# The order of each engine's work ahead of the first recurrence: quad 0 alone in front, the feed-forward spread behind it

### What does this kernel compute?

```python
xn = layernorm(x)
# attention layer on xn (it norms once more: xh), 16 heads of 64, per step t:
kn   = k_t / max(norm(k_t), 1e-12)
pred = S^T kn;  r = clip(v_t - pred, -1, 1)
S = a_t * S;  S = S + b_t * kn (v_t - kn^T S);  o  = S^T q_t
R = aR_t * R; R = R + g_t * kn (r   - kn^T R);  o += R^T q_t
# a, aR = sigmoid(xh Wa + ba), sigmoid(xh WaR + baR); b, g = sigmoid of small projections
# feed-forward layer on xn
h = silu(xn w1 * s1) * (xn w2 * s2)
h = gelu(h h1 * sh1); h = gelu(h h2 * sh2); f = h w3 * s3
out = x + (o Wo + xn) + f
```

### What does the change do?

Each engine's bodies for k = -3 to -1 are replaced by a written list (on TensorE body 0 as well). Quad 0's stages stand first in it; the feed-forward's units stand between and behind them. On TensorE quad 0's q and R gate go to two other PSUM banks, and so do without the waits for the copies. `beta_gamma` comes after the first feed-forward unit. The far sums and the far half of quad 1 move from GpSimd to VectorE, and quad 0's far half moves in front of the second product of `against_state`. The later bodies stay as they were. The diff, cut to its core:

```diff
+        def far(eng, n):
+            need(eng, "cum", 2 * n + 2)
+            need(eng, "e_k", n)
+            cm = v3(cum[:, :], NM)
+            anchor = cm[:, :, SUB + MID:SUB + MID + 1]
+            eng.tensor_tensor(v3(dk[:, 4 * T:6 * T], NM), cm[:, :, 0:SUB], anchor.to_broadcast([P, NM, SUB]), ALU.subtract)
+            eng.tensor_tensor(v3(dk[:, 6 * T:], NM), anchor, cm[:, :, C - 1:C], ALU.subtract).then_inc(s["dfar"], 1)
+        def far_half(eng, n):
+            need(eng, "e_k", n + 1)
+            need(eng, "kn", n + 1)
+            need(eng, "pr_ps", OPS * (n - 1))
+            need(eng, "kend", n - 1)
+            eng.tensor_tensor(v4(Kt[n % 2][:, :], 2, 8)[:, :, :, SUB:2 * SUB], v4(ek[:, 4 * T:6 * T], 2, 8),
+                              v3(kn[:, :], 8)[:, :, 0:SUB].unsqueeze(1).to_broadcast([P, 2, 8, SUB]), ALU.mult).then_inc(s["kfar"], 1)
...
-            for k in range(-3, LAST + 3):
+            blocks_out(0, 0)
+            blocks_out(0, 1)
+            lanes_in(0)
+            keys_out(0)
+            blocks_out(1, 0)
+            blocks_out(1, 1)
+            lanes_out(0)
+            lanes_in(1)
+            keys_in(0)
+            keys_out(1)
+            for k in range(0, LAST + 3):
                 body(k)
...
-                pe.wait_ge(s["xnT_sb"], 2)
+                pe.wait_ge(s["er_sb"], 1)
                 pe.wait_ge(s["ld_bg"], 16 * 3)
...
+            def q_bank(n):
+                return PR1 if n == 0 else PA1
+            def r_bank(n):
+                return PR0 if n == 0 else PA1
...
-                    ins = pe.matmul(PA1[:, p * T:(p + 1) * T], wcol(n, 0, p), xh(n), start=True, stop=True)
+                    ins = pe.matmul(q_bank(n)[:, p * T:(p + 1) * T], wcol(n, 0, p), xh(n), start=True, stop=True)
...
-                need(pe, "q_sb", n + 1)
+                if n:
+                    need(pe, "q_sb", n + 1)
...
-                need(pe, "er_sb", n + 1)
+                need(pe, ("er_sb" if n else "ea_sb"), n + 1)
...
-                need(pe, "ea_sb", n + 1)
+                if n:
+                    need(pe, "ea_sb", n + 1)
...
-                    ins = pe.matmul(PA1[:, p * T:(p + 1) * T], wcol(n, 3, p), xh(n), start=True, stop=True)
+                    ins = pe.matmul(r_bank(n)[:, p * T:(p + 1) * T], wcol(n, 3, p), xh(n), start=True, stop=True)
...
-                if k == -3:
-                    beta_gamma()
...
+            project_k(0)
+            project_a(0)
+            project_r(0)
+            project_q(0)
+            norms(0)
             first_layer(0)
-            for k in range(-3, LAST + 3):
+            beta_gamma()
+            first_layer(1)
+            project_v(0)
+            project_k(1)
+            project_q(1)
+            for g in range(3):
+                products(0, g)
+            first_layer(2)
+            for g in range(3, OPS):
+                products(0, g)
+            project_a(1)
+            first_layer(3)
+            project_r(1)
+            norms(1)
+            project_v(1)
+            second_layer(0, 0)
+            second_layer(0, 1)
+            project_k(2)
+            second_layer(0, 2)
+            project_q(2)
+            second_layer(0, 3)
+            second_layer(1, 0)
+            products(1, 0)
+            products(1, 1)
+            project_a(2)
+            second_layer(1, 1)
+            products(1, 2)
+            products(1, 3)
+            project_r(2)
+            second_layer(1, 2)
+            products(1, 4)
+            products(1, 5)
+            second_layer(1, 3)
+            norms(2)
+            project_v(2)
+            project_k(3)
+            project_q(3)
+            level0_nx(0, 0)
+            level0_nx(0, 1)
+            project_a(3)
+            level0_zd(0, 0)
+            level0_zd(0, 1)
+            project_r(3)
+            level1_nx(0, 0)
+            level1_nx(0, 1)
+            for k in range(1, LAST + 3):
                 body(k)
...
+            clamp_s(0)
+            clamp_r(0)
+            running_sums(0, 0)
+            running_sums(0, 1)
+            norm_k(0)
+            from_anchors(0)
             gate_clamp(0)
             add_bias()
+            operands_k(0)
+            operands_prev(0)
+            own_half(0)
+            operands_q(0)
+            beta_sigmoid()
+            mask_products(0, 0)
             hidden(0)
+            mask_products(0, 1)
+            mask_products(0, 2)
+            mask_products(0, 3)
+            scale_blocks(0, 0)
+            mask_products(0, 4)
+            mask_products(0, 5)
+            scale_blocks(0, 1)
             gate_clamp(1)
-            for k in range(-3, LAST + 3):
+            clamp_s(1)
+            hidden(1)
+            clamp_r(1)
+            running_sums(1, 0)
+            gate_clamp(2)
+            running_sums(1, 1)
+            norm_k(1)
+            far(dve, 1)
+            from_anchors(1)
+            hidden(2)
+            operands_k(1)
+            operands_prev(1)
+            own_half(1)
+            far_half(dve, 1)
+            operands_q(1)
+            gate_clamp(3)
+            hidden(3)
+            clamp_s(2)
+            mask_products(1, 0)
+            mask_products(1, 1)
+            running_sums(2, 0)
+            clamp_r(2)
+            mask_products(1, 2)
+            mask_products(1, 3)
+            scale_blocks(1, 0)
+            norm_k(2)
+            running_sums(2, 1)
+            mask_products(1, 4)
+            mask_products(1, 5)
+            scale_blocks(1, 1)
+            from_anchors(2)
+            operands_q(2)
+            for k in range(0, LAST + 3):
                 body(k)
-                if k == -3:
-                    hidden(3)
...
-            def far(n):
-                need(pool, "cum", 2 * n + 2)
...
                 pool.tensor_tensor(kv[:, KF_S:KF_R + 1:3], ef, late(kn), ALU.mult).then_inc(s["kf"], 1)
+                if n == 0:
+                    far_half(pool, 0)
                 pool.tensor_tensor(kv[:, QF_S:QF_R + 1:3], ef, late(q), ALU.mult)
...
-            def far_half(n):
...
                 a, b = on(k + 3), on(k + 2)
                 if a:
-                    far(k + 3)
+                    far(pool, k + 3)
                     against_state(k + 3)
-                    far_half(k + 3)
+                    far_half(pool, k + 3)
                 if b:
                     small_inverses(k + 2)
 
...
+            far(pool, 0)
+            against_state(0)
+            against_state(1)
+            small_inverses(0)
+            far(pool, 2)
+            against_state(2)
+            far_half(pool, 2)
+            small_inverses(1)
+            for k in range(0, LAST + 3):
                 body(k)
 
...
-                act.activation(q[:, :], PA1[:, :], ACT.Copy).then_inc(s["q_sb"], 1)
+                act.activation(q[:, :], (PR1 if n == 0 else PA1)[:, :], ACT.Copy).then_inc(s["q_sb"], 1)
...
-                    ins = act.activation(ea[:, (y * 2 + p) * T:(y * 2 + p + 1) * T], PA1[:, p * T:(p + 1) * T], ACT.Exp, scale=-1.0, bias=nba[:, col:col + 1])
+                    ins = act.activation(ea[:, (y * 2 + p) * T:(y * 2 + p + 1) * T], (PR0 if (n, y) == (0, 1) else PA1)[:, p * T:(p + 1) * T], ACT.Exp, scale=-1.0, bias=nba[:, col:col + 1])
...
+            gate(0, 0)
+            squares(0)
+            gate(0, 1)
+            log_decay(0, 0)
+            log_decay(0, 1)
+            norms(0)
+            copy_q(0)
+            from_begin(0)
             gate_exp(0)
+            from_anchor(0)
+            beta_exp()
+            to_anchor(0)
+            gate_inverse(0)
             gate_ln(0)
             gate_sigmoid(0)
-            beta_exp()
-            for k in range(-3, LAST + 3):
+            gate_exp(1)
+            copy_v(0)
+            gate_ln(1)
+            gate_sigmoid(1)
+            copy_q(1)
+            gate(1, 0)
+            squares(1)
+            gate(1, 1)
+            gate_exp(2)
+            log_decay(1, 0)
+            log_decay(1, 1)
+            norms(1)
+            gate_ln(2)
+            gate_sigmoid(2)
+            from_begin(1)
+            gate_exp(3)
+            from_anchor(1)
+            to_end(0)
+            to_anchor(1)
+            gate_inverse(1)
+            gate_ln(3)
+            gate_sigmoid(3)
+            copy_v(1)
+            copy_q(2)
+            gate(2, 0)
+            squares(2)
+            log_decay(2, 0)
+            gate(2, 1)
+            log_decay(2, 1)
+            norms(2)
+            from_begin(2)
+            to_end(1)
+            to_anchor(2)
+            load_functions(GELU_SET)
+            for o in range(HT):
+                gelu(0, o)
+            load_functions(LN_EXP_SET)
+            for k in range(0, LAST + 3):
                 body(k)
```

More of the change, by code:

```diff
@@ L48 @@
 NCONST = 512
[L50 to L53, removed]
+FFN_PLACES = {(LAST - 2, "k"): ("h2", 0), (LAST - 2, "a"): ("h2", 1), (LAST - 2, "r"): ("h2", 2),
```

(38 more changed lines are left out.)

### What does the profiler show before the change?

How to read it: one execution, slowest core, us unless ns; L and a number is a source line. 1 busy time by engine, 2 the same in 40 slices (tenths; PEclk the granted TensorE clock), 3 DMA queues, 4 the chain that set the end, 5 groups by cost and what they waited for, 6 DMA issues and landing times.

```text
span 353.6 us, 14338 instructions; the slowest of 8 cores (347.6 to 353.6 us)
## 1 busy us (share of the span) xinstructions
PE 293.8 (83%) x6184; PEld 233.5 (66%) x6184; DVE 231.8 (66%) x493; ACT 137.4 (39%) x279; POOL 158.7 (45%) x313
## 2 busy tenths in 40 slices
PE   0398769967389879999999979999999999998875
PEld 0254326536276767798788858878876877788765
DVE  0527686678262888599869839986984664336562
ACT  1257746459523443363355334443721300100100
POOL 9000712688927365735737461764656004400000
PEclk9999898999566989999999999999999999999999
DMA  6710000300440523043126633321340323131000
GB/s 165 242 64 0 2 2 3 77 26 2 75 134 2 135 48 105 5 76 102 39 49 133 144 132 63 82 70 32 62 137 2 62 60 94 32 66 30 4 17 17
DMA packets 46126, 22.92 MB, mean 65 GB/s; under 512 B 36208, under 2 KB 42992, under 8 KB 46064
## 3 DMA queue, kind: packets, MB, share of 16 engines
q1 hardware_dynamic: 45472, 21.70, 25.1%
q10 hardware_dynamic: 592, 0.30, 0.5%
HBM read 13.94 MB, written 8.06 MB: 62 GB/s over the span
## 4 chain that ended last, share of the span: by engine, by line
PE 62%; DVE 12%; POOL 8%; DMA 7%; issue 6%; ACT 3%; SPq 2%; ACTq 0%; DVEq 0%; POOLq 0%
PE bank L525 8%; PE bank L429 4%; PE bank L543 4%; POOL lane_x L1260 3%; PE bank L555 3%; POOL lane_t L1257 3%; PE bank L567 3%; PE bank L641 3%; PE bank L579 2%; PE bank L669 2%; PE bank L490 2%; PE bank L705 2%; PE bank L606 2%; DMA xa<-in_x 2%; PE bank L628 2%
## 5 line engine op out<-in xcount | busy, mean ns | idle before, releaser
L1257 POOL TENSOR_TENSOR lane_t<-lane_n,lane_x 128x15 f32<-128x15 f32 (+7 forms) x120 | 36.2, 302 | 50.8 <-DMA lane_n<-n_dram 41.9
L525 PE MATMUL bank<-kq,Kt 64*64 64x64 f32 (+1 forms) x1024 | 44.6, 235 | 1.4 <-DVE AS L996 1.0
L1260 POOL TENSOR_TENSOR lane_x<-lane_x,lane_t 128x15 f32<-128x15 f32 (+7 forms) x120 | 41.2, 344 | 9.4
L525 PEld LDWEIGHTS bank<-kq,Kt 64*64 64x64 f32 x1024 | 39.9, 137 | 7.2 <-issue 7.1
L1214 POOL TENSOR_TENSOR dk<-cum 128x512 f32<-128x512 f32 x8 | 8.6, 1076 | 57.9 <-DVE cum L937 57.9
L1448 ACT ACTIVATE oS<-bank 128x512 f32<-128x512 f32 x8 | 4.8, 598 | 50.8 <-PE bank L693 50.8
L1083 DVE TENSOR_TENSOR yS<-bank,betas 128x128 f32<-128x128 f32 x32 | 9.1, 283 | 22.8 <-PE bank L606 22.6
L1430 ACT ACTIVATE kend<-Kt,ek 128x64 f32<-128x64 f32 x96 | 23.7, 335 | 0.0
L996 DVE COPY_PREDICATED AS<-cst,bank 128x384 f32<-128x384 int32 x32 | 18.6, 583 | 5.6 <-PE bank L525 5.4
L937 DVE TENSOR_TENSOR_SCAN cum<-rst,dk 128x512 f32<-128x512 f32 x16 | 19.6, 1226 | 2.4 <-ACT dk L1379 2.4
L1230 POOL TENSOR_TENSOR KQF<-efull,kn 128x768 f32<-128x768 f32 x8 | 17.6, 2198 | 5.4 <-ACT efull L1404 5.4
(11 more groups left out here) (157 smaller groups left out, 793.1 us busy)
## 6 DMA issues: line engine op xcount, KB each, us to landing
k_dram<-kend SPq DMA_DIRECT2D x8, 384.0 KB, 2.5
kend_in<-k_dram SPq DMA_DIRECT2D x32, 96.0 KB, 2.6
wt<-in_win SPq DMA_DIRECT2D x4, 640.0 KB, 8.6
XF<-x_dram SPq DMA_DIRECT2D x32, 64.0 KB, 2.6
lane_n<-n_dram SPq DMA_DIRECT2D x16, 124.0 KB, 3.0
x_dram<-lane_x SPq DMA_DIRECT2D x16, 124.0 KB, 2.3
hw<-in_h1T SPq DMA_DIRECT2D x1, 1024.0 KB, 14.3
n_dram<-AS SPq DMA_DIRECT2D x32, 32.0 KB, 1.8
```

Of the source, the lines that this page charges most:

```text
L525: ins = pe.matmul(v3(dst[hd[h], o:o + kinds * C], kinds)[:, :, i * SUB:(i + 1) * SUB], Kt[n % 2][hd[h], m * 96 + i * SUB:m * 96 + i * SUB ...
L1257: pool.tensor_tensor(tv, lane_n[:, m * SUB + m + 1:m * SUB + BASE].unsqueeze(2).to_broadcast([L, rows, m + 1]), xv[:, m, 0:m + 1].unsqueez ...
L1260: pool.tensor_tensor(xv[:, m + 1:, 0:m + 1], xv[:, m + 1:, 0:m + 1], tv, ALU.subtract).then_inc(s["lane_step"], 1)
```

### How long did it take before?

| what | value |
|---|---|
| median of 3 runs | 355.29 us (354.51 to 358.38) |
| the profiled execution's own time | 355.39 us |
| its span (slowest core, core 5) | 353.6 us; the 8 cores 347.6 to 353.6 |
| busy share of the span | TensorE 83%, VectorE 66%, ScalarE 39%, GpSimd 45% |
| chain that ended last | TensorE 62%, VectorE 12%, GpSimd 8%, DMA 7%, issue 6% |
| mean granted TensorE clock, core 5 | 0.955 |

### What happened to the run time?

Run time went up by 5.5%.

| | before | after |
|---|---|---|
| median of the runs | 356.45 us (4 runs, 354.51 to 358.38) | 375.77 us (4 runs, 374.22 to 378.77) |
| ratio with its 95% interval | | 1.0552 (1.0493 to 1.0610) |
| span, slowest core of the profile | 353.6 us (core 5) | 372.4 us (core 1) |
| mean granted clock of that core | 0.955 | 0.926 |

A forecast was written before the change was run, and what follows sets the result against it. Quad 0's chain bounds the ramp, then TensorE's list: 78 us plus 2 to 6 of waits, first inverse product at 80 to 84 against 96.28, 12 to 16 us earlier, clock 1 to 2 more: 340 us, between 332 and 348.

The forecast's parts named there:

- quad 0's own chain: Ramp: gate, products, substitution, inverse product set its end; after the change the chain would allow the inverse product at 75.
- TensorE's own list: Ramp after the change: 17 us of norms and about 61 us of work make 78 without any gap.
- The gain on quad 0's side: Ramp: quad 0's gate some 6 us earlier, products at about 35 us instead of 53.76, substitution at about 51 instead of 72.75.
- TensorE's waits in order: TensorE's ramp: in-order waits for v of quad 2 and for the gelu add 2 to 6 us.
- The rival: VectorE and ScalarE hold TensorE at hand-overs, ramp ends at 96, quad 1 delayed: 358 us; chances 0.04 within 1%, 0.03 slower.
- VectorE's far work for quad 1: VectorE in the ramp: quad 1's far sums and far half, some 3 us, lie beside the path.
- The rest shifts with the ramp: Behind the ramp: a pipeline of the same bodies that shifts with the first inverse product, 12 to 16 us earlier.
- The clock: First inversion: a warmer clock, at 0.50 to 0.67 before, gives 1 to 2 us more.

The follow-up runs named there:

- VectorE's order: The changed kernel with only VectorE's clamps of units 1 and 3 and hidden products of units 1 and 2 moved forward in its list: 368.86 us.
- all three edits: The changed kernel with quad 0's substitution and inverses early, VectorE's feed-forward steps forward, ScalarE's copy of quad 2's v and gelu behind quad 2's norms: 361.95 us.

### Why was the prediction wrong?

**What bounds.** The ramp is what lies ahead of quad 0's first inverse product. The prediction said that quad 0's own chain sets its end and that TensorE has slack there, 23.5 us passing from GpSimd's substitution to the first inverse product, which the change would leave alone. The chain was read rightly, but it was one of several that end at that point, and the 23.5 us became 41.7 (76.67 to 118.37). With GpSimd doing quad 0's substitution ahead of quad 1's operands and SyncE sending its inverses ahead of quad 1's blocks, the loads of the inverses went out 35 us earlier than in the changed kernel, and the kernel took 379.6 us against 375.8: no gain from quad 0's chain at all. The prediction also said that after the change TensorE's own list would be the limit, at 78 us against 75 for the chain. That held: TensorE's projection of quad 3's q is the last thing ahead of the first inverse product. What it would have to wait for on the way was wrong.

**The gain on quad 0's side.** Quad 0's gate was to start some 6 us earlier; it started 5.2 us earlier (21.43 against 26.60). Its products were forecast at about 35 us; they came at 38.95, against 53.7 before. The substitution was forecast at 51; it started at 76.67, later than the 72.75 before, since GpSimd's new list puts quad 1's operands in front and it stood for 30.8 us for their decays. The prediction did not see this order, though the run just told, which turned it round, shows that it cost nothing.

**The failed step: TensorE's waits in order.** The sum was 17 us up to the norms, 61 us of work and 2 to 6 us of waits. The kernel before had 18.5 us of such waits from 17 us to its first inverse product, so the forecast needed some 12 to 16 of them to vanish, and it gave reasons for quad 0's own steps alone. In the changed kernel they came to 34.7 us. The wait that the forecast named, for v of quad 2 behind the gelu, took 11.8 us alone, against 4.6 before; the others, which it put at nothing, took the remaining 22.9. The same work took some 67 us instead of 61, at granted clocks of 0.73 to 0.91. The 16 us of waits and the 6 of work are the 22 us by which quad 0's first inverse product was later than before.

**The main cause of the 5.5%** is the new interleaving of the lists of VectorE and ScalarE: steps that release TensorE stand behind steps of another chain that are not ready. VectorE's clamp of one feed-forward unit came behind quad 0's masks and held ScalarE for 15.3 us, and ScalarE's copy of quad 1's q came behind it. Quad 1's R gate was 12 us late and quad 2's norms 23 us. The second feed-forward layer, with which TensorE filled quad 1's gaps before, from 38.45 us on, was 32 us late. With four of VectorE's feed-forward steps moved forward in its list and nothing else, the kernel took 368.9 us instead of 375.8, and was 3.4% slower than the kernel before instead of 5.5%. With quad 0's inverses sent early as well, and with ScalarE's copy of quad 2's v and its gelu moved in front of quad 2's decays, it took 362.0 us and was 1.75% slower. So about two thirds of the loss are shown to lie in the order of these lists; the last third was not traced by a run.

The Trainium skill, page "PSUM — Partial Sum Buffer", section "Engine vs sequencer instructions", says that the queues of ScalarE, VectorE and GpSimd are strictly first in, first out, and that matmuls start in program order. The traces agree: ScalarE stood 15.3 us before one logarithm with the copy of quad 1's q behind it, though TensorE had projected that q at 34.83 us.

**The rival.** The prediction named it: VectorE and ScalarE, in order in the new interleaving, hold TensorE at each hand-over, the ramp ends as before, and the kernel takes 358 us. That is within 1% of the kernel before, to which it gave 4 chances in 100; to slower by over 1% it gave 3. It was the right mechanism, mis-sized: the ramp did not end as before but 22 us later, and quads 1 to 3 had lost from 7 to 24 us at the steps compared. VectorE's far work for quad 1 was put beside the path; with it back on GpSimd the kernel took 373.7 us instead of 375.8, so it cost 2 to 4 us at most, in intervals that touch.

**The rest shifts with the ramp.** This step held, with the other sign, if the ramp's end is read from quad 1: in the two kernels and six variants of the changed one, the time from quad 1's first inverse product to the end of the same execution was 218.0 to 219.5 us (medians over the cores). From quad 0's it does not hold. With quad 0's inverses sent early and the copy of quad 2's v and the gelu put in front, quad 0's first inverse product came 9.4 us earlier than in the changed kernel, quad 1's 1.5 us, and the kernel took 375.2 us against 375.8.

**The clock.** One to two us were expected back from a warmer clock. The stops brought a colder one, 0.926 of full speed on average instead of 0.955. The granted clock has two levels, 1.2 and 2.4 GHz. The group of four matmuls that projects quad 3's q took 2.08 us right after a stop of 11.81 us, at a granted clock of 0.50, the lower level; a like group, of quad 2's R gate, took 1.13 us at 93.14 us, in the stretch almost without stops, at 1.00. The Trainium skill, page "TensorE: Matmul & The Clock Gate", section "What's actually happening", says that the array is throttled by default and that activity releases it; the rows agree. The 6 us by which the same work grew in the ramp are an estimate of what the clock cost there. How much of the whole loss is clock was not isolated, for the edits that took away stops warmed the clock too (0.935 on the slowest core with VectorE's order, 0.937 with all three edits).

**What stays open.** The last 1.75% (0.9 to 2.6%). In the best of the kernels tried the second layer still starts at 58.9 us instead of 38.45, TensorE waits 8.1 us before quad 3's S gate, and the far work of quad 1 is still VectorE's. That an earlier second layer would bring the rest back was not tried.

### What carries over to other kernels?

In a software pipeline that several in-order engines run through, moving one item's chain to the front pays only if that chain alone sets the end of the ramp. Check the arrival of every input of the step that ends the ramp, and of the step after it, for the items behind as well. When lists are written out by hand, go through each engine's list and ask of each step that may wait whether something behind it releases the busiest engine. Keep the work that hangs on no chain, such as the feed-forward here, early enough to fill gaps; this last advice rests on the timelines and was not tested by a run. Before forecasting that waits vanish, add up the waits that are there now and say for each why it goes. Do not take a wait of a profile for its worth: the longest one here, 11.8 us, was worth some 4 to 5 us, while moving four short steps of VectorE was worth 6.9.

### What did the runs show of the hardware?

In the rows below, where a large step of VectorE and one of GpSimd overlap, one of the two takes longer, and it is the one that started later. From the timelines, first of the changed kernel, where GpSimd forms its operands at the same time:

```profile
67.76 1.22 DVE L1021 TENSOR_TENSOR dk<-cum 128x1024 f32<-128x1024 f32 x1
68.00 2.65 POOL L1339 TENSOR_TENSOR KQF<-efull,kn 128x768 f32<-128x768 f32 x1 [30.83 <-ACT efull L1515]
...
105.75 2.31 POOL L1339 TENSOR_TENSOR KQF<-efull,kn 128x768 f32<-128x768 f32 x1
106.31 2.83 DVE L1021 TENSOR_TENSOR dk<-cum 128x1024 f32<-128x1024 f32 x1
108.02 2.78 POOL L1342 TENSOR_TENSOR KQF<-efull,q 128x768 f32<-128x768 f32 x1
```

and of the kernel with all three edits, where each of the two runs with the other engine idle:

```profile
95.01 0.24 POOL L263 TENSOR_TENSOR dk<-cum 128x16 f32<-128x16 f32 x1
95.17 0.69 DVE L1033 TENSOR_TENSOR AR<-AR,betas 128x512 f32<-128x512 f32 x1
95.78 1.22 DVE L1021 TENSOR_TENSOR dk<-cum 128x1024 f32<-128x1024 f32 x1
...
99.16 1.80 POOL L1339 TENSOR_TENSOR KQF<-efull,kn 128x768 f32<-128x768 f32 x1 [3.91 <-ACT efull L1515]
```

Alone, the subtraction (L1021) takes 1.22 us and GpSimd's product (L1339) 1.80. Where the product was running first, the subtraction took 2.83; where the subtraction was running first, it took its 1.22 and the product 2.65. The later one ends about where it would if it had waited for the earlier one to end: 108.06 plus 1.22 makes 109.28, and it ended at 109.14; 68.98 plus 1.80 makes 70.78, and it ended at 70.65. That is an estimate from these rows, and GpSimd's spans are rough. A change of order so also changes durations, and a sum made from the rows of the old order misses that. The Trainium skill, page "GPSIMD Engine Reference", section "1. Specifications", says that GpSimd's SBUF interfaces are shared with VectorE, with contention where a VectorE instruction has two SBUF inputs; the subtraction has two (both from one tile), and these rows agree.
